# Three fp32r products for the first layer's scores, constant matmuls while TensorE waits, and a later split of weights

## The chip, the cores and the metric

One core of one Trainium2 chip runs the whole kernel. The metric is the device time of one execution in microseconds (us). TensorE (PE in the profile) multiplies matrices, VectorE (DVE) and ScalarE (ACT) work on elements, GpSimd (POOL) and SyncE (SP) move and gather data.

## What is computed

Four transformer layers in a row on an input of 2 x 1024 tokens of width 128. Each layer has an attention, a layer norm, an expert feed-forward part and a layer norm. The change touches the first layer's attention most, which for 8 heads of width 128 is:

```python
q = jnp.einsum('bim,mhd->bhid', x, wq)
k = jnp.einsum('bim,mhd->bhid', x, wk)
v = jnp.einsum('bim,mhd->bhid', x, wv)
q = _rmsnorm(q)
k = _rmsnorm(k)
q = _rope(q)
k = _rope(k)
s = jnp.einsum('bhid,bhjd->bhij', q * mult, k * mult)
s = s - jnp.asarray(INFTY_APPROX, s.dtype) * mask[None, None]
p = jax.nn.softmax(s, axis=-1)
o = jnp.einsum('bhij,bhjd->bhid', p, v)
return jnp.einsum('bhid,hdm->bim', o, wo)
```

`_rmsnorm` divides a row by the root of the mean of its squares, `_rope` rotates its two halves by a table of cosines and sines, and `mask` leaves each query only the keys up to its own place.

## The kernel before

The stages follow one another: attention and experts of layer 0 (span 0 to 478 and 478 to 577 us), of layer 1 (598 to 1121, then gated experts), of layer 2 (1149 to 1481 and to 1658) and of layer 3 (1700 to 2010 and 2033 to the end), with norms between them. Engines run their own queues in the order in which the code writes them, and meet at semaphores; a `Rises` counts one semaphore over all turns of a stage.

`attention_0` (line 681) goes through 16 units: 4 turns (two heads each) of 4 units (a head and a batch). A unit has 8 steps k, one for each tile of 128 keys. In step k TensorE makes the scores of tile k against all queries from that tile on (`score`, line 765, in chunks of at most 512 columns, the chunk on the diagonal with a bf16 mask added), ScalarE takes the exp (line 878), VectorE adds it into the sums (`add_up`, line 937), and one step later TensorE multiplies it with v (`product`, line 779). The exps of the step before last must be done before a score is written.

Beside that, the same unit prepares the next two. TensorE makes the projections of unit u + 2 in steps 0 to 3, two tiles a step, into one bank (`project`, line 734); ScalarE copies each out (`take`, line 842), and the next projection waits for that. ScalarE squares them in step 4, all 128x2048 at once (`squares`, line 850). VectorE's `early` functions reduce the squares, multiply by cosines, make the first half of the sine part and the roots (Newton steps) in steps 4 to 7; its `late` ones of the next unit make the other half, add, and scale q (`norm_q`) in steps 0 to 2. From step 4 on TensorE turns the rotated q and k of the next unit (`turn_in`, four transposes in each of steps 4 to 7), and ScalarE copies them to `q_ch` and `k_ch` (`copy_in`, line 855), which gives the bank back through `t_copied`. `project` of tile 0 waits for all four copies, `score` of step 0 for three of them and that of step 4 for the fourth:

```python
if k in (0, TB // 2):
    pe.wait_ge(t_copied.sem, t_copied.here(turn, u * 4 + (3 if k == 0 else 4)))
```

Before the first unit a prologue runs the projections of units 0 and 1 with their takes and squares, and then the four `copy_in` of unit 0.

Elsewhere, `turn` (line 269) turns the 16 tiles of a normed state for the next stage: four transposes at a time, each four waiting for the norm (`norm_ready`), copied out by ScalarE. The expert stages of layers 2 and 3 (`turn_in` inside, at line 2252) and of layer 0 begin with transposes that wait for rows gathered by DMA. `attention_64_direct` (line 1025) is the attention of layers 1 and 3; its VectorE splits each next turn's weights into a high and a low part (`split_w`) in step 11 of 16 of the turn's first unit. `split_low` (line 1021) subtracts a high part from its source.

## Time and profile before

| | us |
|---|---|
| median of 3 runs | 2288.29 (2285.94 to 2290.13) |
| the profiled execution | 2287.05 |
| its span | 2285.2 |
| TensorE, VectorE, ScalarE busy in the span | 1886.2 (83%), 1391.9 (61%), 1219.9 (53%) |
| mean granted clock of TensorE | 0.912 |

A busy share is a mean over stages with different limits. The granted clock is given as a part of full speed: 1.00 is 2.4 GHz, 0.50 is 1.2 GHz. In a timeline a row gives the start, the duration, the engine and line, out<-in with shapes, and in brackets the idle time ahead of it with what ended it. An fp32 matmul has two records in a row marked x2, and ends of matmuls are modelled, so what one costs is read from the start of the next.

### The profile page before, as it was taken

How to read it: one execution, taken by the hardware profiler on the slowest of the kernel's cores; microseconds unless marked ns; L12 is line 12 of the kernel's file. 1: busy time of each engine (PE TensorE's matmuls, PEld its weight loads, DVE VectorE, ACT ScalarE, POOL GpSimd, SP SyncE). 2: the span in 40 equal slices, each digit the busy share in tenths (PEclk: the TensorE clock that was granted, in tenths of full speed). 3: DMA queues.
4: the chain of work that ended last, by engine and by line, in shares of the span. 5: the costliest groups of instructions: out<-in, count | busy, mean ns of one | idle time of the engine just before them, and what ended most of it. 6: DMA issues, size and time to landing. Idle time of an engine off the chain costs nothing.

```text
span 2285.2 us, 31110 instructions
## 1 busy us (share of the span) xinstructions
PE 1886.2 (83%) x10159; PEld 1038.5 (45%) x10159; DVE 1391.9 (61%) x3031; ACT 1219.9 (53%) x1822; POOL 201.1 (9%) x209
## 2 busy tenths in 40 slices
PE   6999999956499999999479999849928999943993
PEld 2555555536355445555222222238813444333773
DVE  3777777651677777776584442143476666675665
ACT  3555555522265666665359999723325566542441
POOL 0000000014100000000000000045300000004441
PEclk9999999967699999999779999959959999966996
DMA  9200000021200000000100000032110000021211
GB/s 230 1 1 1 1 0 0 1 88 52 60 13 22 21 21 10 21 21 19 29 1 1 1 0 1 1 117 74 45 39 1 21 21 10 20 94 35 75 42 53
DMA packets 87173, 72.19 MB, mean 32 GB/s; under 512 B 29184, under 2 KB 76048, under 8 KB 86800
## 3 DMA queue, kind: packets, MB, share of 16 engines
q1 hardware_dynamic: 80912, 57.94, 10.0%
q0 software_dynamic: 6144, 12.76, 1.7%
q8 instruction: 65, 1.06, 0.2%
q14 instruction: 52, 0.43, 0.1%
HBM read 47.81 MB, written 22.67 MB: 31 GB/s over the span
## 4 chain that ended last, share of the span: by engine, by line
PE 54%; issue 15%; DVE 14%; ACT 7%; POOL 6%; DMA 2%; DVEq 0%; SPq 0%; ACTq 0%; POOLq 0%
PE ot L1237 7%; PE s L773 6%; PE ot L784 5%; PE s L1217 5%; PE ot L3024 5%; PE s L3049 5%; PE mm L741 4%; PE s L1223 3%; POOL f_rows L2199 3%; POOL sp_outs L2206 3%; PE mm L1260 2%; DVE a1d_k_low L1388 2%; DVE big_c L1414 2%; ACT probs L3102 2%; DVE stats L310 1%
## 5 line engine op out<-in xcount | busy, mean ns | idle before, releaser
L1337 ACT ACTIVATE probs<-s,zeros 128x1024 f32<-128x1024 f32 (+4 forms) x384 | 334.5, 916 | 272.5 <-PE s L1223 271.8
L1237 PE MATMUL ot<-probs,big_c 128*64 128x512 f32 (+3 forms) x1280 | 296.5, 575 | 0.0
L3102 ACT ACTIVATE probs<-s,zeros 128x1024 f32<-128x1024 f32 x256 | 267.2, 1112 | 34.7 <-PE s L3049 32.9
L1414 DVE TENSOR_TENSOR big_c<-big_c,probs 128x1024 f32<-128x1024 f32 (+4 forms) x288 | 247.2, 896 | 58.1 <-ACT probs L1337 56.5
L773 PE MATMUL s<-q_ch,k_ch 128*128 128x512 f32 (+3 forms) x384 | 153.7, 500 | 0.0
L878 ACT ACTIVATE probs<-s,zeros,half 128x1024 f32<-128x1024 f32 (+7 forms) x128 | 106.6, 833 | 87.4 <-PE s L773 78.3
L3049 PE MATMUL s<-q_ch,k_ch 64*128 64x512 bf16 x512 | 143.2, 389 | 8.4 <-ACT probs L3102 6.5
L784 PE MATMUL ot<-probs 128*128 128x512 f32 (+3 forms) x384 | 148.5, 496 | 0.1
L3024 PE MATMUL ot<-probs,wide_w 128*32 128x512 f32 x1024 | 137.6, 610 | 1.1 <-ACT probs L3102 0.4
L1237 PEld LDWEIGHTS ot<-probs,big_c 128*64 128x64 f32 x1280 | 74.7, 135 | 129.5 <-issue 126.1
L741 PE MATMUL mm<-wide_w,x_ch 128*128 128x384 f32 (+1 forms) x256 | 118.2, 546 | 11.1 <-ACT probs L848 9.5
L1217 PE MATMUL s<-a1d_q_rows,a1d_k_high 128*128 128x512 f32 (+3 forms) x384 | 115.2, 400 | 7.6 <-DVE a1d_x_lo L1023 7.1
L2189 POOL IOTA f_x_row<- 128x32 int32 x8 | 1.4, 208 | 1318.0 <-DVE x_tok L328 910.2
L945 DVE TENSOR_TENSOR nrm<-nrm,probs 128x896 f32<-128x896 f32 (+6 forms) x112 | 76.9, 687 | 65.9 <-ACT probs L878 65.8
L2281 PE MATMUL ot<-f_w_raw,f_hid_t 128*128 x736 | 101.7, 282 | 14.4 <-DVE f_hid_t L2455 14.4
L281 PE MATMUL mm<-const,x_tok 128*128 128x128 f32 x96 | 23.5, 426 | 100.1 <-DVE x_tok L328 90.0
L2206 POOL DMA_INDIRECT sp_outs<-f_rows_in x92 | 93.4, 1015 | 140.6 <-ACT f_rows_in L2338 125.0
L2281 PEld LDWEIGHTS ot<-f_w_raw,f_hid_t 128*128 128x128 f32 x736 | 91.5, 195 | 20.1 <-issue 20.1
L847 ACT COPY big_c<-mm 128x256 f32<-128x256 f32 x128 | 47.0, 368 | 96.6 <-PE mm L741 96.6
L3049 PEld LDWEIGHTS s<-q_ch,k_ch 64*128 64x128 bf16 x512 | 28.2, 94 | 154.0 <-ACT probs L3102 140.5
L2455 DVE COPY f_hid_t<-s 128x512 f32<-128x512 f32 x92 | 63.0, 687 | 53.4 <-PE s L2272 53.4
L1388 DVE SCALAR_TENSOR_TENSOR a1d_q_rows<-mm,big_b,a1d_q_rows 64x512 fp32r<-64x512 f32 x60 | 45.0, 749 | 82.6 <-ACT a1d_q_rows L1311 81.4
(366 smaller groups left out, 3531.6 us busy)
## 6 DMA issues: line engine op xcount, KB each, us to landing
out_w<-rec_dram SPq DMA_DIRECT2D x48, 256.0 KB, 3.8
f_w_raw<-in_f_w SPq DMA_DIRECT2D x16, 512.0 KB, 7.1
f_rows<-zero_row SPq DMA_DIRECT2D x4, 1518.0 KB, 14.3
f_rows_in<-f_rows SPq DMA_DIRECT2D x12, 396.0 KB, 5.4
f_raw<-in_f_w SPq DMA_DIRECT2D x8, 514.0 KB, 6.9
f_rows_in<-f_rows SPq DMA_DIRECT2D x8, 330.0 KB, 5.5
nrm<-sp_outs SPq DMA_DIRECT2D x4, 512.0 KB, 4.8
nrm_ch<-sp_outs SPq DMA_DIRECT2D x4, 512.0 KB, 4.7
```

Of the source, the lines that this page charges most:

```text
L741: nc.tensor.matmul(project_bank[:, 0:3 * D], x_ch[:, tile * P:(tile + 1) * P], wqkv[:, bass.ds((t * 2 + u // 2) * (3 * D), 3 * D)], start= ...
L773: ins = nc.tensor.matmul(dst[:, a:z], k_ch[:, b, k * P:(k + 1) * P], q_ch[:, b, a:z], start=True, stop=not own)
L784: ins = nc.tensor.matmul(ot[:, a:z], v[u][:, k, :], probs[:, k % RING, a:z], start=(k == 0), stop=(k == TB - 1 or z <= CH and k == TB // 2 ...
L1217: nc.tensor.matmul(s[h][:, a:z], k_over[u][:, keys], q_rows[:, u, a:z], start=True, stop=False)
L1237: ins = nc.tensor.matmul(ot[h * DK:(h + 1) * DK, a:z], v[:, b, k, 0 if shared else h, :], probs[:, (2 * k + h) % RING, a:z], start=(k == 0 ...
L1337: nc.scalar.activation(probs[:, i % RING, low:T], s[h][:, low:T], ACT.Exp, bias=zeros[:], scale=scale).then_inc(exp_done.sem, 1)
L1414: nc.vector.tensor_tensor(part, part, probs[:, i % RING, low_of(k):T], ALU.add).then_inc(summed.sem, 1)
L2206: gp.indirect_dma_start(out=outs, out_offset=bass.IndirectOffsetOnAxis(ap=rows[:, g, D:D + 1].bitcast(U32), axis=0), in_=rows[:, g, 0:D], ...
L2281: ins = nc.tensor.matmul(ot[:, g // 2 % 2 * CH + g % 2 * P:g // 2 % 2 * CH + (g % 2 + 1) * P], hid_t[:, g % 2, f, :], raw[:].rearrange("p ...
L3024: ins = nc.tensor.matmul(ot[DV * h:DV * (h + 1), c * CH:(c + 1) * CH], v_one[:, b, k, h, :], probs[:, (k % 2) * G2 + h, c * CH:(c + 1) * C ...
L3049: ins = nc.tensor.matmul(s[i % 2][:, c * CH:(c + 1) * CH], k_rows[rows_of(h), b, h // 2, k * P:(k + 1) * P], q_rows[rows_of(h), b, h // 2, ...
L3102: nc.scalar.activation(probs[:, (k % 2) * G2 + h, :], s[i % 2][:], ACT.Exp, bias=zeros[:], scale=D2 ** -0.5).then_inc(exp_done.sem, 1)
```

## The change

**Scores.** `q_ch` and `k_ch` hold high parts rounded to fp32r (`q_high`, `k_high`), new tiles hold the rests (`q_low`, `k_low`, in places that are free in this stage), and a score is the sum of three fp32r products instead of one fp32 product. `copy_in` casts to the high part and VectorE's new `take_low` subtracts it from the turned bank; `take_low`, not the cast, now raises `t_copied`. `project` of tile 0 waits for one release fewer.

**Squares.** ScalarE squares each tile of q and of k by itself with a row sum as second output, 16 instructions of 128x128, four in each of steps 1 to 4 in place of one of 128x2048 in step 4, and VectorE's reduction is gone; the sums have two buffers. VectorE's order becomes: both halves of the sine part in step 0, the addition in step 1, roots in step 2, `norm_q` in step 3, a `take_low` ahead of each add in steps 4 to 7, `by_cos` at the end of step 7.

**Constants.** `keep_busy` issues fp32 products of constants, 128x512, into a score bank that nobody reads: 8 ahead of the transposes of each `turn` but the first, 14 ahead of the first `turn_in` of layers 2 and 3's experts, 24 ahead of that of layer 0's.

**Split.** `split_w` of the next turn moves from step 11 to step 15.

```diff
@@ -266,12 +266,19 @@
+        def keep_busy(pe, times):
+            for _ in range(times):
+                nc.tensor.matmul(s0[:, 0:CH], ident, const[:, 0:CH], start=True, stop=True)
         def turn(src, dst, loaded=False, back=NT):
...
             def tensor(pe):
+                if not loaded:
+                    keep_busy(pe, 8)
@@ -294,6 +301,10 @@
             dve_step.done(dve, nc.vector.tensor_scalar(v, src, scale, eps, ALU.mult, ALU.add))
+            root_of(dve, dst, v)
+        def root_of(dve, dst, v):
@@ -693,11 +704,14 @@
             square = big_b[:, 2 * T:4 * T].rearrange("p (t k c) -> p t k c", t=TB, k=2)
+            q_high, k_high = over("a0_q_high", "q_ch", 0, [P, B, T]), over("a0_k_high", "k_ch", 0, [P, B, T])
+            q_low, k_low = over("a0_q_low", "x_tok", 0, [P, B, T]), over("a0_k_low", "big_c", 4 * T, [P, B, T])
...
             wqkv, wo = wide_w, out_w
-            mean_sq, root_v = var_eps[:, 0:2 * TB], var_eps[:, 2 * TB:4 * TB]
+            mean_sq = [var_eps[:, b * 2 * TB:(b + 1) * 2 * TB] for b in range(B)]
+            root_v = rstd[:, 2 * TB:4 * TB]
@@ -709,6 +723,7 @@
             q_turned = Rises(sem("a0_q_turned"), UNITS * 4)
+            high_copied = Rises(sem("a0_high_copied"), UNITS * 4)
@@ -737,7 +752,7 @@
                     if i == 0:
-                        wait(pe, t_copied, t, (u - 1) * 4)
+                        wait(pe, t_copied, t, (u - 1) * 4 - 1)
@@ -770,8 +785,11 @@
                         own = a == k * P
-                        ins = nc.tensor.matmul(dst[:, a:z], k_ch[:, b, k * P:(k + 1) * P], q_ch[:, b, a:z],
-                                               start=True, stop=not own)
+                        keys = slice(k * P, (k + 1) * P)
+                        nc.tensor.matmul(dst[:, a:z], k_high[:, b, keys], q_high[:, b, a:z], start=True, stop=False)
+                        nc.tensor.matmul(dst[:, a:z], k_high[:, b, keys], q_low[:, b, a:z], start=False, stop=False)
+                        ins = nc.tensor.matmul(dst[:, a:z], k_low[:, b, keys], q_high[:, b, a:z], start=False,
+                                               stop=not own)
@@ -847,15 +865,20 @@
-                def squares(t, u):
-                    act.wait_ge(p_copied.sem, p_copied.here(t, (u + 1) * TB))
-                    wait(act, summed, t, u)
-                    nc.scalar.activation(square, qk[:, u % 2], ACT.Square).then_inc(squared.sem, 1)
+                def squares(t, u, i):
+                    act.wait_ge(p_copied.sem, p_copied.here(t, u * TB + i + 1))
+                    if i == 0:
+                        wait(act, summed, t, u - 1)
+                    for x in range(2):
+                        ins = nc.scalar.activation(square[:, i, x, :], qk[:, u % 2, i, x, :], ACT.Square,
+                                                   accum_out=mean_sq[u % 2][:, 2 * i + x:2 * i + x + 1])
+                    if i == TB - 1:
+                        ins.then_inc(squared.sem, 1)
...
                 def copy_in(t, u, q):
                     act.wait_ge(q_turned.sem, q_turned.here(t, u * 4 + q + 1))
-                    dst = (q_ch, k_ch)[q // 2]
-                    nc.scalar.copy(dst[:, u % 2, (q % 2) * CH:(q % 2 + 1) * CH], m(q)).then_inc(t_copied.sem, 1)
+                    dst = (q_high, k_high)[q // 2]
+                    nc.scalar.copy(dst[:, u % 2, (q % 2) * CH:(q % 2 + 1) * CH], m(q)).then_inc(high_copied.sem, 1)
@@ -882,8 +905,9 @@
                                 copy_out(*earlier)
-                            if PROJECT * k == TB and not (last and u >= 2):
-                                squares(*later)
+                            if 1 <= k <= TB // PROJECT and not (last and u >= 2):
+                                for i in range(PROJECT * (k - 1), PROJECT * k):
+                                    squares(*later, i)
@@ -891,7 +915,8 @@
                         take(0, u, i)
-                    squares(0, u)
+                    for i in range(TB):
+                        squares(0, u, i)
@@ -899,18 +924,21 @@
             def vector(dve):
...
-                def sum_squares(t, u):
+                def take_low(t, u, q):
+                    dve.wait_ge(high_copied.sem, high_copied.here(t, u * 4 + q + 1))
+                    part = slice((q % 2) * CH, (q % 2 + 1) * CH)
+                    high, low = ((q_high, q_low), (k_high, k_low))[q // 2]
+                    split_low(low[:, u % 2, part], m(q), high[:, u % 2, part]).then_inc(t_copied.sem, 1)
+                def by_cos(t, u):
                     dve.wait_ge(squared.sem, squared.here(t, u + 1))
-                    nc.vector.tensor_reduce(mean_sq.rearrange("p (t k) -> p t k", k=2), square, AX.X, ALU.add
-                                            ).then_inc(summed.sem, 1)
-                def by_cos(t, u):
...
                 def roots(t, u):
+                    nc.vector.tensor_scalar(root_v, mean_sq[u % 2], 1.0 / D, RMS_EPS, ALU.mult, ALU.add).then_inc(summed.sem, 1)
                     dve.wait_ge(summed.sem, summed.here(t, u + 1))
-                    inverse_root(dve, rms.rearrange("p t k -> p (t k)"), mean_sq, root_v, 1.0 / D, RMS_EPS)
+                    root_of(dve, rms.rearrange("p t k -> p (t k)"), root_v)
@@ -931,8 +959,7 @@
-                early = (sum_squares, by_cos, upper_by_sin, roots)
-                late = (lower_by_sin, rotate, norm_q)
+                late = ((upper_by_sin, lower_by_sin), (rotate,), (roots,), (norm_q,))
@@ -962,13 +989,16 @@
                                 sums.invert(dve, *earlier, rec_sum[:, 0:TB])
+                            if k >= TURN_STEP and not (last and u == UNITS - 1):
+                                take_low(*following, k - TURN_STEP)
...
                             if k < len(late) and not (last and u == UNITS - 1):
-                                late[k](*following)
+                                for part in late[k]:
+                                    part(*following)
...
                                 norm_group(*earlier, OUT_STEPS.index(k))
-                            if k >= TURN_STEP and not (last and u >= 2):
-                                early[k - TURN_STEP](*later)
+                            if k == TB - 1 and not (last and u >= 2):
+                                by_cos(*later)
@@ -976,11 +1006,14 @@
                 dve.wait_ge(tab_loaded, 16)
-                for part in early + late:
-                    part(0, 0)
-                for part in early:
-                    part(0, 1)
-                each_turn(dve, body, TURNS, UNITS * (ROOT_STEPS + 2))
+                by_cos(0, 0)
+                for parts in late:
+                    for part in parts:
+                        part(0, 0)
+                for q in range(4):
+                    take_low(0, 0, q)
+                by_cos(0, 1)
+                each_turn(dve, body, TURNS, UNITS * (ROOT_STEPS + 1))
@@ -1447,7 +1480,7 @@
                                     scale_out(*earlier)
-                                if i == SCALE_AT + 1 and not b and not last:
+                                if i == STEPS - 1 and not b and not last:
@@ -2286,6 +2319,7 @@
                 wait_for(pe, w_split, 1)
+                keep_busy(pe, 14)
@@ -2660,6 +2694,7 @@
+                keep_busy(pe, 24)
```

Three places in the order of the queues follow. First TensorE at the end of step 7 and the start of the next unit: transposes (`big_a` is the rotated q and k), score, product, projection, score. Before:

```order
L761 MATMUL mm<-const,big_a 128x128 x3
L773 MATMUL s<-q_ch,k_ch 128x128 [waits attention_exp_done]
L776 MATMUL s<-const_b 128x128
L780 REGISTER_ALU
L784 MATMUL ot<-probs 128x256 [waits attention_exp_done]
L625 ISA
L625 ISA [waits a0_p_copied]
L741 ISA [waits a0_t_copied]
L741 MATMUL mm<-wide_w,x_ch 128x384
```

And after:

```order
L776 MATMUL mm<-const,big_a 128x128 x3
L789 MATMUL s<-a_q_high,a_k_high 128x128 [waits attention_exp_done]
L790 MATMUL s<-a_q_low,a_k_high 128x128
L791 MATMUL s<-a_q_high,a_k_low 128x128
L794 MATMUL s<-const_b 128x128
L798 REGISTER_ALU
L802 MATMUL ot<-probs 128x256 [waits attention_exp_done]
L636 REGISTER_ALU [waits a0_p_copied]
L756 MATMUL mm<-wide_w,x_ch 128x384 [waits a0_t_copied]
```

The order is the same; one score becomes three, and the wait ahead of the projection counts one release fewer.

Second, ScalarE from the end of step 3 to the start of step 5 (`big_c` are the takes, `probs` the v part of a take or an exp). Before:

```order
L847 COPY big_c<-mm 128x256 [waits attention_projected]
L848 COPY probs<-mm 128x128
L858 COPY q_ch<-mm 128x512 [waits a0_q_turned]
L878 ACTIVATE probs<-s,zeros,half 128x512 [waits attention_summed,attention_pv_done,attention_scored]
L853 ACTIVATE big_b<-big_c 128x2048 [waits a0_summed,a0_p_copied]
L858 COPY q_ch<-mm 128x512 [waits a0_q_turned]
```

And after:

```order
L866 COPY probs<-mm 128x128
L873 ACTIVATE big_b,var_eps<-big_c 128x128 [waits a0_p_copied]
L873 ACTIVATE big_b,var_eps<-big_c 128x128
L873 ACTIVATE big_b,var_eps<-big_c 128x128 [waits a0_p_copied]
L873 ACTIVATE big_b,var_eps<-big_c 128x128
L881 CAST a_q_high<-mm 128x512 [waits a0_q_turned]
L901 ACTIVATE probs<-s,zeros,half 128x512 [waits attention_summed,attention_pv_done,attention_scored]
```

Four of the small squares now stand ahead of the first cast; four more stand behind the exp of step 4, where the large one stood.

Third, TensorE ahead of the first expert group of layer 2 (`f_rows_in` are the gathered rows; layer 3 has the same). Before:

```order
L2242 MATMUL mm<-route_w,nrm_ch 128x128 [waits sparse_bias_done,sparse_w_copied]
L2242 MATMUL mm<-route_w,nrm_ch 128x128 x3
L2252 MATMUL mm<-const,f_rows_in 128x128 [waits sparse_w_split,sparse_rows_loaded00,sparse_picked,sparse_bias_done]
L2252 MATMUL mm<-const,f_rows_in 128x128 [waits sparse_rows_loaded00] x3
```

And after:

```order
L2275 MATMUL mm<-route_w,nrm_ch 128x128 [waits sparse_bias_done,sparse_w_copied]
L2275 MATMUL mm<-route_w,nrm_ch 128x128 x3
L272 MATMUL s<-const 128x512 [waits sparse_w_split,sparse_picked,sparse_bias_done]
L272 MATMUL s<-const 128x512 x13
L2285 MATMUL mm<-const,f_rows_in 128x128 [waits sparse_rows_loaded00] x4
```

The constants stand between the waits for the router's results and the wait for the gathered rows.

## Rows read from the trace of the kernel before

**Rows 1.** Busy time of each engine by stretch: PE, PEld, DVE, ACT, POOL; granted clock, DMA.

```profile
56.00:256.00 200.00, 197.85 (x834) 115.17 (x834) 149.10 (x263) 114.34 (x232) 0.00 (x0) 1.00 0.09 1
490.00:495.00 5.00, 4.33 (x21) 3.93 (x19) 0.00 (x0) 2.97 (x3) 0.00 (x0) 0.50 0.94 368
575.00:580.00 5.00, 1.68 (x15) 1.48 (x14) 0.78 (x3) 0.00 (x0) 3.80 (x4) 1.00 0.12 39
580.00:585.00 5.00, 0.00 (x0) 0.00 (x0) 0.00 (x0) 0.00 (x0) 0.98 (x2) 0.52 0.31 94
```

**Rows 2.** Timeline of TensorE around a unit's seam in the first attention, and at a turn.

```profile
213.07 0.22 PE L776 MATMUL s<-const_b 128*128 128x128 bf16 x1
...
213.79 0.91 PE L741 MATMUL mm<-wide_w,x_ch 128*128 x2
214.54 1.02 PE L773 MATMUL s<-q_ch,k_ch 128*128 128x512 f32 x2
215.40 0.22 PE L776 MATMUL s<-const_b 128*128 128x128 bf16 x1
215.45 1.08 PE L773 MATMUL s<-q_ch,k_ch 128*128 128x512 f32 x2
216.37 0.81 PE L741 MATMUL mm<-wide_w,x_ch 128*128 x2
...
232.94 0.66 PE L761 MATMUL mm<-const,big_a 128*128 128x128 f32 x4 [0.19 <-ACT probs L848]
```

**Rows 3.** Timeline of TensorE: fp32r products in the second layer's attention.

```profile
707.58 0.30 PE L1217 MATMUL s<-a1d_q_rows,a1d_k_high 128*128 128x128 f32 x1
707.73 0.23 PE L1219 MATMUL s<-const_b 128*128 128x128 bf16 x1
...
712.78 0.50 PE L1203 MATMUL mm<-a1d_x_hi,a1d_w_hi 128*128 128x512 f32 x1
713.12 0.39 PE L1204 MATMUL mm<-a1d_x_lo,a1d_w_hi 128*128 128x512 f32 x1
713.35 0.39 PE L1205 MATMUL mm<-a1d_x_hi,a1d_w_lo 128*128 128x512 f32 x1
```

**Rows 4.** Timeline of ScalarE in one unit of the first attention.

```profile
213.04 0.58 ACT L858 COPY k_ch<-mm 128x512 f32<-128x512 f32 x1 [0.57 <-PE mm L761]
...
217.92 0.28 ACT L848 COPY probs<-mm 128x128 f32<-128x128 f32 x1
218.08 0.39 ACT L666 COPY sum_rows<-mm 128x256 f32<-128x256 f32 x1
...
229.77 0.88 ACT L878 ACTIVATE probs<-s,zeros,half 128x640 f32<-128x640 f32 x1 [1.32 <-PE s L773]
```

**Rows 5.** Instructions by line and shape: duration in ns (min/median/max), first and last start.

```profile
L1023 DVE TENSOR_TENSOR a1d_x_lo<-x_ch,a1d_x_hi x4: 691/692/693, 604.4 to 619.1; 128x512 fp32r<-128x512 f32 x4
...
L413 ACT ACTIVATE nrm<-res,var_eps x32: 477/478/493, 1132.5 to 1702.7; 128x128 f32<-128x128 f32 x32
...
L853 ACT ACTIVATE big_b<-big_c x16: 1898/1899/1912, 32.6 to 422.4; 128x2048 f32<-128x2048 f32 x16
...
L904 DVE TENSOR_REDUCE var_eps<-big_b x16: 2285/2286/2287, 34.7 to 424.3; 128x16 f32<-128x2048 f32 x16
```

**Rows 6.** Timeline of VectorE in steps 2 and 3 of that unit.

```profile
227.09 1.22 DVE L931 TENSOR_TENSOR big_a<-big_a,rstd 128x1024 f32<-128x1024 f32 x1
...
230.69 0.83 DVE L945 TENSOR_TENSOR nrm<-nrm,probs 128x640 f32<-128x640 f32 x1 [1.24 <-ACT probs L878]
```

**Rows 7.** Timeline of TensorE where it starts after a wait.

```profile
486.84 3.97 PE L281 MATMUL mm<-const,x_tok 128*128 128x128 f32 x16 [8.62 <-DVE x_tok L328]
...
1541.22 1.08 PE L2252 MATMUL mm<-const,f_rows_in 128*128 128x128 f32 x4 [16.07 <-DMA f_rows_in<-f_rows]
...
1543.55 0.63 PE L2262 MATMUL s<-f_w_high,f_x_low 128*128 x1
1543.97 0.63 PE L2263 MATMUL s<-f_w_low,f_x_high 128*128 x1
```

## The prediction

> **What bounds the kernel now.** I read the busy time by stretch first, then the timeline of one unit, then ScalarE and VectorE inside that unit, and last the places where TensorE starts after a long wait. In the first attention stage TensorE is the bound: it is busy 197.85 of 200 us at a granted clock of 1.00, VectorE 149.10 and ScalarE 114.34 [rows 1]. So what the change takes off TensorE's queue in that stage shortens the stage, and work added to ScalarE or VectorE costs nothing until it arrives late at one of TensorE's waits. The stage has 16 units of the same make, so a saving of 0.1 us in one is 1.6 us. Outside of it, TensorE starts four stretches on the path at half clock after 8 to 16 us of waiting: two turns, one of them at 486.84, and the first expert groups of two layers, one of them at 1541.22 [rows 7].
>
> **Scores, steady part.** An fp32 score of 512 columns holds TensorE 0.86 us (214.54 to 215.40), the mask behind it 0.055, the second chunk 0.92 (215.45 to 216.37); one of 128 columns by its share 0.22 [rows 2]. Three fp32r products that follow other work take 0.34 + 0.23 + 0.23 = 0.80, since the products of lines 1203 to 1205 start 0.34 and 0.23 apart; a 128-column one has its successor 0.15 behind it [rows 3]. Behind a mask I take 0.1 over the columns' own time, the same step that the first product shows, so 0.31 + 0.47 = 0.78. A unit has 12 chunks: 4 second ones of 512 (each saves 0.14, together 0.55), 2 first ones of 512 (0.05 each), 2 of 384 (0.03 to 0.1), 2 of 256 (lose 0.05 each) and 2 of 128 (0.22 becomes about 0.42, lose 0.2 each). The sum is 0.55 + 0.10 + 0.14 - 0.10 - 0.40, about 0.3 us per unit. Bounds: 0.1 if every change of weights costs the 0.1, 1.2 if all run at the 0.23 pitch with nothing between.
>
> **The unit's seam.** Project 0 now stands idle from 213.55 (the mask at 213.07, 0.055, and 256 columns of product at half of 0.86) to 213.79, 0.24 us, for ScalarE's fourth copy, which starts 213.04 and lasts 0.58 [rows 2, 4]. Afterwards it asks for three of four releases, and score 0 asks for three already now, so this wait goes. What is late next is the third release, which is now VectorE's take_low behind ScalarE's cast: ScalarE idles 0.57 ahead of the fourth copy, so the third is over by 212.47 at the latest, and 0.69 (the nearest row, a high/low subtraction of 128x512 [rows 5]) with two hand-overs of 0.05 to 0.1 makes 213.3, against 213.55. The fourth is asked for by score 4 alone, half a unit on. I book the 0.24; a VectorE that is late by more than 0.25 would begin to bring it back. Together 0.54 x 16 = **8.6 us saved**, bounds 2 to 19.
>
> **ScalarE and VectorE in the unit.** The one Square of 1.90 us becomes 16 of 128x128, each with a row sum. No row of before has a row sum. Below stands a copy of 128x128 that lets the next start after 0.16 us (217.92 to 218.08), above an activation of 128x128 with two extra operands at 0.48 [rows 4, 5]. I take 0.27, since the plain copy of that size lasts 0.28 and a sum to write out can hardly be less than the bare pitch. The page "VectorE: DVE Perf Modes" of the Trainium skill (Two Vector instructions with no wait between them) says that an operation which writes out its accumulator is two instructions; it says so of VectorE, and no row here shows it for ScalarE; by it a square would be two such pitches, 0.32, and the sum 1.6 us worse. Four squares a step take 1.1 us. ScalarE has the room: ahead of exp 3, at 229.77, it waits 1.32 us [rows 4], so at 0.27 that exp is not late. VectorE loses a reduction of 2.29 and gains four take_low of 0.69 [rows 5]: 0.5 us more per unit, in a stage where it is busy three quarters of the time [rows 1]. norm_q moves from step 2 to step 3, behind the add of step 3 (230.69, 0.83 us): 231.5 + norm_q's 1.22 (as at 227.09) + a tiny scale and two hand-overs, some 0.2, gives 232.9, and the first turn of the next q starts at 232.94, after an idle 0.19 [rows 2, 6]. That is as late as now, so I cost it at nothing; the cover is thin, and a later exp 3 shows there one to one. take_low stands ahead of each add in steps 4 to 7 and gives a turn bank back two steps before it is asked for: nothing.
>
> **Prologue.** Here nothing covers the squares: the one Square of 1.90 [rows 5] stands in ScalarE's queue between the takes of unit 0 and those of unit 1, for which TensorE's next project waits, and a second one between the takes of unit 1 and copy_in. Sixteen at 0.27 are 4.3, so 2.4 more, twice: 4.8. copy_in's banks are then given back by VectorE, one take_low of 0.69 and a hand-over later, about 0.8 at score 0. **5.6 us lost**, bounds 2.2 (0.16 each) and 12.4 (0.48). The first layer's attention so gains 3.0.
>
> **Constants in the waits.** At 486.84 TensorE has waited 8.62 us and its 16 transposes take 3.97 us; the clock is 0.50 still in 490 to 495; there are two such turns (the other, ahead of the third layer's experts, has waited 0.1 us longer) [rows 1, 7]. Eight fp32 products of 512 columns are 8 x 0.86 = 6.9 us at full clock, and 1.7 to 2.6 more if the first two or three run at half: 6.9 to 9.5. The first place has 8.62, so its end is 0 to 0.9 late; the second has about as much. Warm transposes would be worth about 2, but ScalarE's copies of 0.58 then set the pace, so 1.2 each; I book 0.9 and 1.2. Fourteen constants ahead of the expert groups are 12.0 + 1.7 to 2.6 = 13.7 to 14.6 us in a wait of 16.07, so they end 1.5 to 2.4 us ahead of the rows' arrival at 1541.22. The products there start 0.42 apart on arrival (1543.55 to 1543.97), against 0.23 warm [rows 3, 7], and eight of them run so: 1.6 us, in two layers. Together **5.3 us saved**, bounds 9 saved and 1 lost. The turns after the other stages wait much longer (constants end far ahead of their use), and so, by the count of 24 in a longer wait, do those in the first layer's experts: nothing.
>
> What speaks for the clock holding over the gap: the stretch 575 to 580 has only 1.68 us of work and still shows 1.00, the next has none and shows 0.52 [rows 1]. Against it: 490 to 495 shows 4.33 of 5 us busy, by transposes and tiny router products, and a clock of 0.50 [rows 1]. The page "TensorE: Matmul & The Clock Gate" (Part 4, PE-mode transpose) says that transposes do not count as TensorE's activity for the clock. The trace agrees with that in the 490 row. By it, the four transposes ahead of the first products would not hold the clock that the constants raised.
>
> **split_w.** Four short operations of VectorE, some 0.7 us, once per turn, move from step 11 to step 15 of unit 0. Their reader is the product at 712.78 [rows 3], which comes several us behind step 15 in a stretch where VectorE has idle time. Nothing, bounds 1 us either way.
>
> **Sum.** -8.6 + 5.6 - 5.3 = -8.3 us against the profiled execution's 2287.05 (span 2285.2 and 1.9 around it): 2278.8, so 2279. That execution is 1.2 us below the median of 2288.29, which I leave inside the range. About 4.6 us (0.2%) is what a measurement of this kernel can tell from no change.
>
> **Rivals.**
> (1) *Squares are dear; slower.* At 0.48 each, the prologue loses 12.4. In step 4 the four squares behind exp 4 take 1.9 us, so the cast of turn 1 and exp 5 end some 0.65 us after product 5 wants them, which takes the unit's 0.54 back: 12.4 + 1.7 - 5.3 = +8.8, 2296. It decides from about 0.42 us a square. For it: 0.48 for a square tile with operands; against it: the 0.16 pitch of plain copies.
> (2) *The constants bring nothing.* The clock falls again before its use, or the first transposes drop it. Then they are worth 0 to +1 and the sum is -3.0 to -2.0: about 2284.5. For and against as above.
> (3) *norm_q is the new seam.* In step 2 VectorE now has the roots, eleven tiny dependent operations, behind an add and ahead of three additions to the result, and in step 3 norm_q. If that runs 0.5 us late in each unit, the next q's turn waits in each unit and the steady part saves nothing but 0.04 x 16 = 0.6: 2287.05 + 5.6 - 5.3 - 0.6, about 2287. For it: the turn's 0.04 us of slack; against: VectorE idles 1.24 us ahead of the add of step 3 today [rows 6], though with norm_q (1.22) still in the step before.
> (4) *Weight loads all hide.* Three products at 0.23 throughout save 1.2 per unit instead of 0.3, 14 us more: about 2265.
>
> **How the numbers follow.** Forecast 0.47, rival 1 0.18, rival 2 0.17, rival 3 0.13, rival 4 0.05. Of the forecast's cases nearly all lie more than 4.6 us below; of rivals 2 and 3 nearly all within 4.6 us of no change, with 0.03 above. Faster 0.52, same 0.27, slower 0.21. The range leaves out most of rival 4 and the dear half of rival 1: 2266 to 2294.
>
> **What would show it.** The period of a unit falls by about 0.5 us; the products of 512 columns start 0.23 to 0.34 apart; no idle before project 0, and no more than today's 0.19 ahead of the next q's first turn. The first score comes about 5.6 us later. Squares with their sums stand 0.27 apart. The transposes after the first attention last less than 3.9 us, with a clock above 0.5 in 485 to 495, and the first expert products start 0.23 apart. A square near 0.5, or an idle TensorE ahead of that turn or of product 5 in each unit, would make the prediction wrong; so would a clock of 0.5 in the first products behind the constants.

## The result, and the profile after

The median is 2268.56 us (2266.19 to 2271.17) against 2288.94 beside it: a ratio of 0.9913, with an interval of 0.9896 to 0.9930, so 20 us faster with an interval of 16 to 24. The forecast was 8.3 us faster. The profiled execution has a span of 2265.6 against 2285.2, and a mean clock of 0.938 against 0.912. Where the 19.5 us between the two profiled spans lie, by the same instruction in both:

| stretch | before | after | difference |
|---|---|---|---|
| start of the span to exp 0 of the first unit | 58.53 | 65.98 | +7.45 |
| exp 0 to the last output products of the first attention | 418.47 | 400.46 | -18.01 |
| to the first product of the first layer's experts | 58.94 | 56.33 | -2.61 |
| to the turn ahead of the third layer's experts | 953.50 | 950.04 | -3.46 |
| to the first product of the fourth layer's experts | 625.76 | 624.91 | -0.85 |
| to the end | 169.97 | 167.92 | -2.05 |

TensorE is still the bound of the first attention, with less to spare elsewhere: busy time of PE, PEld, DVE, ACT and POOL in the stretch that stands first in [rows 1], the clock behind them:

```profile
56.00:256.00 200.00, 193.63 (x941) 130.17 (x942) 155.89 (x289) 140.96 (x488) 0.00 (x0) 1.00 0.11 1
```

TensorE has 193.63 instead of 197.85 us of 200, while it gets through 7.9 units instead of 7.5; ScalarE went from 114 to 141, VectorE from 149 to 156.

The timeline of TensorE at a turn and at the seam, which answers to [rows 2]:

```profile
206.50 0.66 PE L776 MATMUL mm<-const,big_a 128*128 128x128 f32 x4 [0.19 <-ACT probs L866]
206.91 0.47 PE L789 MATMUL s<-a_q_high,a_k_high 128*128 128x512 f32 x1
207.22 0.39 PE L790 MATMUL s<-a_q_low,a_k_high 128*128 128x512 f32 x1
207.45 0.40 PE L791 MATMUL s<-a_q_high,a_k_low 128*128 128x512 f32 x1
...
212.40 0.60 PE L776 MATMUL mm<-const,big_a 128*128 128x128 f32 x4
212.75 0.30 PE L789 MATMUL s<-a_q_high,a_k_high 128*128 128x128 f32 x1
...
213.12 0.23 PE L794 MATMUL s<-const_b 128*128 128x128 bf16 x1
...
213.68 0.81 PE L756 MATMUL mm<-wide_w,x_ch 128*128 x2
214.03 0.69 PE L789 MATMUL s<-a_q_high,a_k_high 128*128 128x512 f32 x1
...
215.83 0.81 PE L756 MATMUL mm<-wide_w,x_ch 128*128 x2
```

The period of a unit is 25.33 us (the same turn comes again at 231.83), against 26.76. The products of 512 columns stand 0.23 apart, as in [rows 3], and the first of three takes 0.31 behind transposes. But what stands ahead of a first product got shorter: the four fp32 transposes hold TensorE from 206.50 to 206.91 and, in the second place, from 212.40 to 212.75, 0.35 to 0.41, where a full 0.43 to 0.49 passed before (232.94 and its successor). Behind a project it is the same: the one at 213.68 has the score's first product 0.35 behind it, while the one at 215.83, with fp32 work behind it, holds TensorE for 0.65 (to 216.48). So the step onto fp32r is paid back by the work ahead of it. There is no idle ahead of the project at 213.68.

Sixteen times the 1.43 us of the period would be 22.9; the stage gained 18.0. The last two units gained 0.3 together, and the two in the middle 0.85 and 0.71. There ScalarE stands still ahead of a take, with no wait that the profile shows, and the next project waits for it 0.92 us:

```profile
266.99 0.37 ACT L865 COPY big_c<-mm 128x256 f32<-128x256 f32 x1 [2.34 <-issue]
```

Why it does is not shown. It stands so, for 2.0 to 2.4 us, in all six profiles with only small squares in the prologue, and in none of the three with a large one there.

ScalarE's squares, and VectorE's chain to `norm_q` (L959):

```profile
202.26 0.31 ACT L873 ACTIVATE big_b<-big_c 128x128 f32<-128x128 f32 x1
202.46 0.20 ACT L873 ACTIVATION_READ_ACCUMULATOR big_b<-big_c 128x1 f32 x1
202.56 0.30 ACT L873 ACTIVATE big_b<-big_c 128x128 f32<-128x128 f32 x1
...
203.32 0.88 ACT L901 ACTIVATE probs<-s,zeros,half 128x640 f32<-128x640 f32 x1
```

```profile
204.24 0.82 DVE L972 TENSOR_TENSOR nrm<-nrm,probs 128x640 f32<-128x640 f32 x1
...
205.06 1.22 DVE L959 TENSOR_TENSOR big_a<-big_a,rstd 128x1024 f32<-128x1024 f32 x1
```

A square with its row sum is two records, the ACTIVATE and a read of the accumulator; one pair follows the other after 0.30 (202.26 to 202.56), 0.293 in a long row. Four of them end ahead of exp 3 at 203.32, which is not late. norm_q ends at 206.28 and the turn starts at 206.50 after the same idle of 0.19 as before.

The prologue, with its two sets of squares and take_low bare on the path (the second pair of turns waits 3.83 us for VectorE, and score 0 comes at 63.01, where it came at 56.5):

```profile
59.55 1.97 PE L776 MATMUL mm<-const,big_a 128*128 128x128 f32 x8 [3.83 <-DVE a_q_low L1056]
...
63.01 1.20 PE L789 MATMUL s<-a_q_high,a_k_high 128*128 128x512 f32 x1
```

The constants (L272) and the turns behind them, first after the first attention, then ahead of the third layer's experts, to be held against the first row of [rows 7]:

```profile
467.45 8.91 PE L272 MATMUL s<-const 128*128 128x512 f32 x16
476.28 1.43 PE L288 MATMUL mm<-const,x_tok 128*128 128x128 f32 x8
478.31 1.11 PE L288 MATMUL mm<-const,x_tok 128*128 128x128 f32 x8 [0.60 <-DVE x_tok L339]
480.10 5.78 PE L2093 MATMUL mm<-route_w,x_ch 128*128 128x8 f32 x32 [0.68 <-ACT x_ch L295]
...
1463.94 7.03 PE L272 MATMUL s<-const 128*128 128x512 f32 x16
1472.81 1.43 PE L288 MATMUL mm<-const,x_tok 128*128 128x128 f32 x8 [1.83 <-DVE x_tok L339]
1474.84 1.94 PE L288 MATMUL mm<-const,x_tok 128*128 128x128 f32 x8 [0.60 <-DVE x_tok L339]
1477.45 7.00 PE L2093 MATMUL mm<-route_w,x_ch 128*128 128x8 f32 x32 [0.67 <-ACT x_ch L295]
```

In the first place the constants end as the norm does, the transposes run at full clock (1.43 us for eight) and the router's products take 5.78 us instead of 6.99: 2.0 us saved by the end of the router. Of these, 0.8 stand from the first transpose to the router's first product (3.82 instead of 4.64), and every profile with the constants shows at least as much. The router's own products, first to last, take 4.2 to 6.6 us in the four profiles without constants and 3.5 to 6.0 in the nine with them, so the other 1.2 are not shown to be the constants'. In the second they end 1.83 us before the norm, the first eight transposes are quick, the second eight wait for VectorE's norm and take 1.94, and the router's 7.00 is what it was before: 4.64 us from the first transpose to the router, 4.65 before. Nothing is saved (in the runs with 15 constants and with four products 0.8 is).

The constants ahead of the third and of the fourth layer's expert groups:

```profile
1509.30 13.76 PE L272 MATMUL s<-const 128*128 128x512 f32 x28 [0.78 <-DVE res L2465]
1524.33 0.66 PE L2285 MATMUL mm<-const,f_rows_in 128*128 128x128 f32 x4 [1.28 <-DMA f_rows_in<-f_rows]
...
1526.38 0.63 PE L2295 MATMUL s<-f_w_high,f_x_low 128*128 x1
1526.80 0.63 PE L2296 MATMUL s<-f_w_low,f_x_high 128*128 x1
...
2080.91 14.66 PE L272 MATMUL s<-const 128*128 128x512 f32 x28 [0.78 <-DVE res L2465]
2096.18 0.66 PE L2285 MATMUL mm<-const,f_rows_in 128*128 128x128 f32 x4 [0.60 <-DMA f_rows_in<-f_rows]
...
2098.05 0.40 PE L2295 MATMUL s<-f_w_high,f_x_low 128*128 x1
2098.29 0.40 PE L2296 MATMUL s<-f_w_low,f_x_high 128*128 x1
```

With 14 of them the third layer's constants end 1.28 us before the rows arrive, and the products run 0.42 apart, as before. In the fourth layer the pause is 0.60, and they run 0.23 apart; the granted clock of the first products is 0.52 in the third layer (1525.8 to 1529.3) and 1.00 in the fourth (2097.7 to 2099.6). The first pass of four products and what goes with it takes 1.03 us there instead of 1.86, the second 0.92 instead of 1.71, so 1.6 us. In these two places the constants differ in how long they take, 13.76 against 14.66, with a granted clock of 0.89 and 0.84 while they run.

### The profile page after: what moved, and what is told of

Read it like the earlier page. It is cut to its first block, busy times and chain, and to the rows that moved or that the text cites. A ratio compares the mean times of both kernels' runs of the same rounds, so it can differ in the third digit from the quotient of the medians.

```text
span 2265.6 us, 32469 instructions
## 1 busy us (share of the span) xinstructions
PE 1953.1 (86%) x10551; PEld 1094.5 (48%) x10551; DVE 1400.1 (62%) x3079; ACT 1261.8 (56%) x2318; POOL 199.6 (9%) x209
## 4 chain that ended last, share of the span: by engine, by line
PE 53%; issue 15%; DVE 15%; ACT 7%; POOL 6%; DMA 2%; DVEq 0%; SPq 0%; ACTq 0%; POOLq 0%
PE ot L1270 7%; PE ot L802 5%; PE s L1250 5%; PE ot L3059 5%; PE s L3084 5%; PE mm L756 4%; PE s L1256 3%; POOL f_rows L2232 3%; POOL sp_outs L2239 3%; PE mm L1293 2%; DVE a1d_k_low L1421 2%; PE s L789 2%; DVE big_c L1447 2%; ACT probs L3137 2%; PE s L790 1%
## 5 line engine op out<-in xcount | busy, mean ns | idle before, releaser
L272 PE MATMUL s<-const 128*128 128x512 f32 x200 | 95.6, 637 | 1.6 <-DVE res L2465 1.6
L1250 PEld LDWEIGHTS s<-a1d_q_rows,a1d_k_high 128*128 128x128 f32 x384 | 71.7, 192 | 36.7 <-ACT probs L1370 18.7
```

The costliest lines, as they stand in the source:

```text
L1250: nc.tensor.matmul(s[h][:, a:z], k_over[u][:, keys], q_rows[:, u, a:z], start=True, stop=False)
```

## The experiments

**The three parts alone.** The first keeps only the first attention's part:

```diff
-                if not loaded:
-                    keep_busy(pe, 8)
...
-                keep_busy(pe, 14)
...
-                keep_busy(pe, 24)
...
-                                if i == STEPS - 1 and not b and not last:
+                                if i == SCALE_AT + 1 and not b and not last:
```

> The first attention's part of the change alone (three products, 16 small squares, take_low), without the constants and with split_w in its old place. Theory of the traces: the gain of the change sits here, since a unit lasts 1.4 us less and the prologue 7.4 us more; about 10.5 us faster than before, last product of the stage near 466.5 instead of 477.0. Theory of the prediction: the scores save 0.54 us a unit, the prologue loses 5.6; 3 us faster, and the rest comes from elsewhere.

Measured: 2277.07 us against 2287.67 for the kernel before, ratio 0.9954 (0.9940 to 0.9968), 10.5 us faster; the last output products of the stage at 466.61. The gain of the change sits mostly in the first attention, against the forecast's 3.0.

The second puts the constants alone on the kernel before:

```diff
+                if not loaded:
+                    keep_busy(pe, 8)
...
+                keep_busy(pe, 14)
...
+                keep_busy(pe, 24)
```

> The constant products alone on the kernel before. Theory of the traces: 2 us saved at the turn behind the first attention, nothing at the turn ahead of the third layer's experts, 0.5 us at the first groups of the third layer's experts and 2.5 us in the fourth's; about 5 us faster. Rival: what lies between the stages (2.5 us at the end of the second layer's attention) comes from the constants too, then 8 us or more. Second rival: the constants' end delays the transposes behind the first attention by up to 0.9 us.

Measured: 2282.68 us, ratio 0.9972 (0.9961 to 0.9984), 6.4 us faster with an interval of 3.7 to 8.9. The first passes of the experts look as in the changed kernel: 1.73 us in the third layer, 1.03 in the fourth, where 1.87 and 1.86 passed before. The transposes behind the first attention start 9.84 us after the last output products with the constants and without, so the constants do not delay them. The rival on 8 us or more is not excluded by the time alone.

The third is split_w alone:

```diff
-                                if i == SCALE_AT + 1 and not b and not last:
+                                if i == STEPS - 1 and not b and not last:
```

> The later split_w alone on the kernel before. Theory of the prediction: nothing, within 1 us. Rival: the 2.5 us that the second layer's attention lost less at its end (a late read of the reciprocals at 1072) come from it, then 2 to 3 us faster and VectorE does not wait there for the DMA into out_w.

Measured: 2288.29 us, ratio 1.0000 (0.9991 to 1.0009). No effect is seen, within 2 us. The second layer's attention ends 1.7 us earlier against its start in this profile, 2.1 in that of the constants, and 0.5 later in that of the attention's part, and of the three only split_w touches that stage. What differs there is whether VectorE waits for the reciprocals to come back from memory. Each profile has one such wait at the stage's end, and in the kernel before there is another:

```profile
1072.03 1.23 DVE L1428 TENSOR_TENSOR o_ch<-o_ch,out_w 128x1024 f32<-128x1024 f32 x1 [0.89 <-DMA out_w<-rec_dram]
```

Six of the thirteen profiles have such a second wait, of 0.5 to 1.3 us, with split_w early or late, and from the turn ahead of the stage to the next one they take 549.3 to 551.6 us; the other seven take 548.5 to 549.6. The -3.46 of the table's fourth row is in good part of this kind and no effect of the change. The three parts add up to 17 us, within the interval of 16 to 24 of the whole change.

**The seam.** On the kernel before:

```diff
-                        wait(pe, t_copied, t, (u - 1) * 4)
+                        wait(pe, t_copied, t, (u - 1) * 4 - 1)
```

> Only the wait of project 0 changed, from four copies of the unit to three, on the kernel before. If the 0.24 us of idle TensorE ahead of project 0 is a true stall and nothing else is late behind it: 15 units x 0.24, about 3.6 us faster, period of a unit 26.5 instead of 26.74. Rival: score 0 or the exps come late instead, then no difference.

Measured: 2283.52 us, ratio 0.9980 (0.9971 to 0.9989), 4.6 us faster with an interval of 2.5 to 6.6; a unit lasts 26.59 instead of 26.76. TensorE at the seam (the last product, then project 0), first the product in the kernel before, ahead of the project at 213.79 of [rows 2], then both in this one:

```profile
213.12 0.65 PE L784 MATMUL ot<-probs 128*128 128x256 f32 x2
...
213.61 0.65 PE L784 MATMUL ot<-probs 128*128 128x256 f32 x2
214.10 0.81 PE L741 MATMUL mm<-wide_w,x_ch 128*128 x2
```

The product at 213.61 is followed by the project after 0.49, where 0.67 passed in the kernel before. Of the booked 0.24 us, 0.17 are real in the period, and if it is worth as much in the changed kernel, the other 1.26 of the change's 1.43 per unit belong to the products.

**The prologue's squares.** The changed kernel with

```diff
-                    for i in range(TB):
-                        squares(0, u, i)
+                    square_all(u)
...
+                reduce_all(0)
                 by_cos(0, 0)
...
+                reduce_all(1)
                 by_cos(0, 1)
```

where `square_all` is one Square of 128x2048 and `reduce_all` VectorE's reduction.

> The changed kernel, but the prologue squares units 0 and 1 by one Square of 128x2048 each with VectorE's reduction, as before the change; the units themselves keep the small squares. If the squares of the prologue lie bare on the path, twice (4.68 for sixteen against 1.82 for the large one): exp 0 of the first unit 5.7 us earlier than in the changed kernel, and the whole 5.7 us shorter, about 2263. Rival: the second set is hidden beside take_low and the turns, then half of it, 2.9 us.

Measured: 2263.60 us, ratio 0.9895 (0.9876 to 0.9913); exp 0 at 60.92 instead of 65.98. Both sets of squares lay bare: 5.1 us. TensorE, second pair of turns and first score:

```profile
54.08 1.97 PE L777 MATMUL mm<-const,big_a 128*128 128x128 f32 x8 [1.11 <-DVE a_q_low L1073]
...
57.53 1.20 PE L790 MATMUL s<-a_q_high,a_k_high 128*128 128x512 f32 x1
```

The wait for take_low is 1.11 us now, not 3.83. The units are as in the changed kernel, but for the two in the middle, which are 0.6 us shorter each.

**The squares in the units.** The changed kernel with the large Square in step 4 again and the reduction at the end of step 7:

```diff
-                            if 1 <= k <= TB // PROJECT and not (last and u >= 2):
-                                for i in range(PROJECT * (k - 1), PROJECT * k):
-                                    squares(*later, i)
+                            if PROJECT * k == TB and not (last and u >= 2):
+                                squares(*later)
...
                 def by_cos(t, u):
+                    sum_squares(t, u)
```

> The changed kernel with the squares as before everywhere: one Square of 128x2048 in step 4 and VectorE's reduction of 2.29 us, put ahead of by_cos at the end of step 7; three products and take_low stay. If VectorE has no room for it once take_low is there: the next q's turn comes 1.0 to 1.3 us late in each unit, a unit lasts 26.4 instead of 25.33, and against the changed kernel 16 us are lost in the units and 5.7 gained in the prologue, about 2279. Rival, the prediction's view that VectorE has a quarter of the stage idle: a unit stays at 25.3, the whole at about 2263.

Measured: 2272.93 us, ratio 0.9941 (0.9923 to 0.9958); units of 25.97 to 26.11 in the middle of the stage and of 25.6 ahead of it and behind. VectorE at the end of step 7 (L928 is the reduction), then TensorE's next turn:

```profile
211.22 0.28 DVE L969 TENSOR_TENSOR nrm<-nrm,probs 128x128 f32<-128x128 f32 x1
211.41 2.28 DVE L928 TENSOR_REDUCE var_eps<-big_b 128x16 f32<-128x2048 f32 x1
213.61 2.28 DVE L934 TENSOR_TENSOR big_a<-big_c,nrm_ch 128x2048 f32<-128x2048 f32 x1
```

```profile
203.46 0.65 PE L776 MATMUL mm<-const,big_a 128*128 128x128 f32 x4 [0.47 <-DVE big_a L956]
```

VectorE goes from the reduction into by_cos and into the copy of exp 0 without a pause, and the turn waits 0.47 us for norm_q (L956) instead of 0.19. So VectorE is the bound there: with take_low in its queue it has no room for the reduction. The small squares are worth 0.65 us a unit in the middle and 0.25 outside of it; the run with the large squares in the prologue alone, which differs from this one in the units only, is 9.3 us faster, and what they cost in the prologue is 5. The size lay between the two theories: VectorE was late by less than I had counted.

**One constant more.**

```diff
-                keep_busy(pe, 14)
+                keep_busy(pe, 15)
```

> The changed kernel with 15 constants instead of 14 ahead of the expert groups of the third and fourth layer. In the third layer the constants of the changed kernel end 1.3 us before the rows arrive and the first products run 0.42 apart; in the fourth they end 0.6 before, and the products run 0.23 apart. Theory (the length of the pause before the first product decides): with 15 the third layer's first eight products run 0.23 apart, 1.5 us saved there, and the fourth's start at most 0.3 us later. Rival (that stage's transposes drop the clock whatever stands ahead of them): 0.42 apart as before, nothing saved.

Measured: 2268.32 us, ratio 0.9924 (0.9906 to 0.9942): as the changed kernel in the whole. At the place itself (third layer):

```profile
1527.65 0.60 PE L2285 MATMUL mm<-const,f_rows_in 128*128 128x128 f32 x4
...
1529.44 0.39 PE L2295 MATMUL s<-f_w_high,f_x_low 128*128 x1
1529.67 0.40 PE L2296 MATMUL s<-f_w_low,f_x_high 128*128 x1
```

The products run 0.23 apart, and the first pass takes 1.03 us instead of 1.81: the pause ahead of the rows decides, not the four transposes. In the whole 1.5 us are less than these runs can tell, and in both layers the constants now end at the rows' arrival or behind it. But the pause shrank by 1.28 us, and the fifteenth constant is only 0.43 of that: the constants here also ran at a mean granted clock of 0.84, against 0.89 in the changed kernel. So this run does not show that the one constant did it. That the pause decides is shown by all profiles of the study together: it is 1.19 to 1.45 in eight places (six in the third layer, two in the fourth), and the products fall to 0.43 apart within the first pass in all of them; it is 0.86 or less in ten (three in the third layer, seven in the fourth), and they run 0.23 apart in all of these. In the run with four products the third layer has the short pause (0.15) and the quick products, and the fourth the long one (1.33) and the slow.

**The mask behind both chunks.**

```diff
-                        if own:
-                            ins = nc.tensor.matmul(dst[:, a:a + P], ident_b, mask_kq, start=False, stop=True)
+                    ins = nc.tensor.matmul(dst[:, k * P:(k + 1) * P], ident_b, mask_kq, start=False, stop=True)
```

> The changed kernel with the mask product behind both chunks of a score in steps 0 to 3, so that the second chunk's first fp32r product follows an fp32r product and not the bf16 mask. Theory of the prediction (a first product costs 0.08 to 0.1 over its columns wherever it follows other work): four such starts less per unit, 0.3 us a unit, 5 us faster than the changed kernel. Theory of the trace after (such a start only overlaps what stands ahead of it: the work before a score ends 0.08 earlier in the records where an fp32r product follows): under 0.1 us a unit, within 1.5 us of the changed kernel.

Measured: 2270.31 us, ratio 0.9929 (0.9912 to 0.9945), and units of 25.34 against 25.33. TensorE from the first chunk's last product on (the second chunk, the mask and the next project):

```profile
215.55 0.39 PE L791 MATMUL s<-a_q_high,a_k_low 128*128 128x512 f32 x1
215.78 0.39 PE L789 MATMUL s<-a_q_high,a_k_high 128*128 128x512 f32 x1
216.00 0.39 PE L790 MATMUL s<-a_q_low,a_k_high 128*128 128x512 f32 x1
...
216.52 0.86 PE L756 MATMUL mm<-wide_w,x_ch 128*128 x2
217.22 0.38 PE L801 MATMUL ot<-probs 128*128 128x128 f32 x2
```

The second chunk's first product follows the first chunk's last after 0.23, and the next one after 0.22, with nothing lost. But the project behind the mask (which lies between 216.00 and 216.52) takes 0.70 (216.52 to 217.22), where it took 0.65 (215.83 to 216.48 in the changed kernel). What a change of kind costs at one place is given back at another; there is no price of 0.1 per start to be saved.

**The best of these.** The prologue with large squares, with the casts of unit 0 ahead of the second large Square, and 15 constants:

```diff
-                    square_all(u)
+                    if not u:
+                        square_all(u)
                 for q in range(4):
                     copy_in(0, 0, q)
+                square_all(1)
...
-                keep_busy(pe, 14)
+                keep_busy(pe, 15)
```

> The changed kernel with three edits: one large Square with VectorE's reduction for both units of the prologue, the casts of the first unit ahead of the second of these squares, and 15 constants ahead of the expert groups. Theory: 5.0 to 5.7 us less in the prologue, 1.8 more since the second Square leaves the path, 1 to 1.5 in the third layer's experts; 8 us faster than the changed kernel, about 2260.5. Rival: the second Square then delays the first take and exp 0 by as much as it gave, 2262 to 2263.

Measured: 2262.17 us, ratio 0.9890 (0.9874 to 0.9907), the fastest of the kernels with all three products, 5 to 6 us under the changed one by the ratios and the medians. Exp 0 comes at 59.86, 1.1 us earlier than with the large squares alone; the whole differs by 1.4, within the noise. The first score comes 0.6 earlier (56.89 for 57.53), not 1.8, and the whole lies where the rival had it.

**Fewer and more products.** Without the third product of each score, and with a fourth:

```diff
-                        ins = nc.tensor.matmul(dst[:, a:z], k_low[:, b, keys], q_high[:, b, a:z], start=False,
-                                               stop=not own)
```

> The changed kernel without the third product of each score (k_low by q_high left out). If TensorE alone bounds a unit, 12 products at columns/2.4 GHz + 0.022 go: 4608/2400 + 0.26 = 2.2 us, and a unit lasts 23.15 instead of 25.33, the whole 34 us less. Rival (VectorE's way through norm_q to the next q's turn has almost no room): idle grows ahead of that turn and a unit stays above 23.8.

```diff
+                        nc.tensor.matmul(dst[:, a:z], k_low[:, b, keys], q_low[:, b, a:z], start=False, stop=False)
```

> The changed kernel with a fourth product in each score (k_low by q_low added). A product that follows another fp32r product is 12 times columns/2.4 GHz + 0.022, 2.2 us per unit: a unit of 27.5 instead of 25.33, the whole 34 us longer. Rival (a product costs as in the prediction's bound with 0.1 for every change of weights): 2.2 + 12 x 0.08 = 3.1, a unit of 28.5.

Measured, one execution each: 2237.50 with two and 2303.65 with four products. With four a unit lasts 27.53, 2.20 more, just the 4608 columns at 2.4 GHz (1.92 us) with 0.022 for each of 12 products. With two it lasts 23.2 to 23.7, mostly 23.3, and the turn waits longer:

```profile
196.28 0.65 PE L776 MATMUL mm<-const,big_a 128*128 128x128 f32 x4 [0.71 <-DVE big_a L958]
```

The idle ahead of the turn is 0.71 here, and between 0.37 and 0.72 in most units of the middle, instead of 0.19, for norm_q (L958): VectorE's chain is what comes next when TensorE's queue shrinks. But most of the 2.2 us is kept.

## Why the prediction was wrong in size

- **Scores, steady part: the step that failed.** It priced three products of 512 columns at 0.34 + 0.23 + 0.23 behind other work, and 0.31 for a first one behind a mask, and so came to 0.3 us per unit. Measured are 1.26 per unit without the seam (1.43 less 0.17). The 0.08 to 0.1 of a first product was read from the gap between two starts in [rows 3], but in the profile after the record ahead of it is shorter by as much; I booked the loss at 12 chunks and not what stands ahead of them. A chunk of 128 columns was to lose 0.2: four transposes and its products take 0.72 after (212.40 to 213.12), against 0.66 before, a loss of 0.06. The fourth product shows the price of a further product, columns at 2.4 GHz plus 0.022; the shorter transposes and projects, and the moved mask that saved nothing, show that a first one costs no more in the period. That is rival 4, which was named with 1.2 us per unit and 2265, and got a chance of 0.05. So TensorE as what bounds the stage was right, and the price of a product within it wrong. The 1.26 lie at the upper bound of 1.2 and a little over; the bounds of 2 to 19 us for the stage left the seam out at their upper end, and the stage gained 18.0. The forecast of the whole came 12 us short.
- **The seam**: the wait went, and score 0 did not wait for take_low; 0.17 measured for 0.24 booked.
- **ScalarE and VectorE in the unit**: no exp came late, and the turn's idle is the same 0.19. The squares measured 0.293 for 0.27: each is two records, and the second adds about 0.13 to the bare pitch of 0.16, less than a whole second pitch. The Trainium skill ("VectorE: DVE Perf Modes", Two Vector instructions with no wait between them) says of VectorE that an operation which also writes out its accumulator is two instructions; the trace agrees, and shows the same for ScalarE. Rival 1 (0.48 a square) fell. Rival 3 did not come, but it is what stands next, as the runs with the large square and with two products show.
- **Prologue**: 5.6 booked. Over the profiles the first score starts at 56.50 to 57.53 with the old prologue (four) and at 62.86 to 63.52 with the new (six), 6.0 later on the means, and at 57.35 and 57.53 with the large squares. Exp 0 comes 7.45 later between the two profiles of the result, but with the old prologue it came at 58.53, 61.12, 61.34 and 59.84: the first fp32 products of the first score start 0.43 apart in the kernel before, and 0.85 in the three others. By the means of exp 0, 60.2 in these four and 66.4 in the four with the new prologue and three products, it is 6.2.
- **Constants**: 5.3 booked, 6.4 measured (3.7 to 8.9), but at other places than booked. Behind the first attention 0.8 for 0.9 in every profile, and 2.0 in this one, with the router; ahead of the third layer's experts 0 for 1.2, and at its first groups 0.1 for 1.6, since the constants ended too early; in the fourth layer 1.6 for 1.6. Rival 2 held at two places of four. The gain in the fourth layer is partly luck: the forecast had the constants end 1.5 to 2.4 us ahead of the rows, and every measured pause of 1.19 or more left the products at half clock or let them fall to it. The constants end later than that since they first wait 0.78 for the router's results, which the forecast left out. The Trainium skill ("TensorE: Matmul & The Clock Gate", Part 4, PE-mode transpose) says that transposes do not count for the clock as other work does; whether they do cannot be told here, as four of them stand between the pause and the products where the products are quick and where they are slow. The row from 490 to 495, from which the prediction read agreement, holds mostly the router's products.
- **split_w**: nothing, as said.

## What to carry to other kernels

When a start-to-start gap in a timeline is taken as the price of an instruction, look at the gap ahead of it too: what a record loses at one kind of work to the next may have been booked already by its neighbour. An engine that binds a stage repays every 0.1 us per unit, so a term that repeats 12 times per unit deserves the bound's two ends worked out before one is chosen. Work that is free inside a loop is not free in its prologue; a different form for the prologue alone was the cheapest gain here. Work that keeps the clock up must end as the awaited data arrive: pauses of 1.19 to 1.45 us gave the gain away in eight places of eight, and how long the constants take differs from execution to execution.

## What the runs showed that I had not expected

A square of 128x128 with a row sum costs ScalarE 0.293 us in a row, as two records of 0.31 and 0.20. Constants that ended 1.19 to 1.45 us before the rows' arrival left the first products at half clock or let them fall to it, in six profiles in the third layer and in two in the fourth; constants that ended 0.86 us or less before did not, in either.
